# One near-bias table per head, keys and values in reversed token order, four staging buffers

### What does this kernel compute?

```python
def _layernorm(h, axis=-1): ...
h = jnp.einsum('bhid,oi,od->bho', x, weighted_sum, weight)   # 512 image tokens, 256 wide
h = jnp.concatenate([h, txt], axis=1)                         # 128 text tokens: L = 640

# attention, 16 heads of 16
qkv = _layernorm(h) @ w_qkv.T
scores = jnp.einsum('bhqd,bhkd->bhqk', q, k) * D ** -0.5
# buckets depend on (key token - query token) alone; beyond 128 tokens they are constant on each side
scores = scores + rel_bias_table[buckets(mem - ctx)]
attn = jax.nn.softmax(scores, axis=-1)
h = h + einsum('bhqk,bhkd->bhqd', attn, v) @ w_proj.T + b_proj
# then: spiking MLP, state-space layer, ternary MLP
```

### Which lines change?

One strip of 512 numbers per head is written once to DRAM. One table per head, `near`, is read from it with overlapping rows, one load of 768 KB per group of heads, and serves maxima and exponentials alike. For that, keys and values stand in reversed token order: each normalised tile is turned once by the identity (queries) and once by a reversed identity (keys and values), and both results are copied out. The space of `bias_k` holds the reversed features and two more staging buffers for the split, so no block waits for a store. The mixing weights are all made by VectorE, eight products, and TensorE waits for each; two of the four x loads and the load of `wqkv` are issued later; the order of SyncE's issues in attention changes; the absolute values and the extra work of the ternary weights stand two and four exponentials earlier. One-hot constants and buckets stay as they are.

```diff
-COPIES = 32
...
-        skew_k = dram("skew_k", (H, COPIES, STRIP), F32)
-        skew_q = dram("skew_q", (H, COPIES, STRIP), F32)
+        strip_dram = dram("strip_dram", (H, STRIP), F32)
...
-        def near(skew, p0, first, step, n):
-
-            return bass.AP(skew.tensor, first * COPIES * STRIP + P - 1 - p0,
-                           [[STRIP - 1, COPIES], [step * COPIES * STRIP, n], [1, NEAR]])
+        spare = bias_k[:, :, :].rearrange("p h x -> p (h x)")
+        reverse, y_rev = spare[:, 0:P], spare[:, P:P + KC * L].rearrange("p (c t) -> p c t", c=KC)
+        spare_parts = spare[:, P + KC * L:P + KC * L + 3 * L].bitcast(BF16).rearrange("p (u s t) -> p u s t", u=2, s=3)
+
+        near = bias_q[:, NEAR:NEAR + H * BIAS_PITCH].rearrange("p (h x) -> p h x", h=H)[:, :, 0:NEAR]
 
         def load_near(sp, g):
-            for p0 in range(0, P, COPIES):
-                sp.dma_start(bias_q[p0:p0 + COPIES, NEAR:NEAR + H * BIAS_PITCH].rearrange(
-                    "p (h x) -> p h x", h=H)[:, g * HG:(g + 1) * HG, 0:NEAR],
-                    near(skew_q, p0, g * HG, 1, HG)).then_inc(near_in[g], 16)
-                sp.dma_start(bias_k[p0:p0 + COPIES, g * DVE_PER_GROUP:(g + 1) * DVE_PER_GROUP, :],
-                             near(skew_k, p0, DVE_HEADS[g * DVE_PER_GROUP], 1, DVE_PER_GROUP))\
-                  .then_inc(near_in[g], 16)
+            rows = bass.AP(strip_dram.tensor, g * HG * STRIP, [[1, P], [STRIP, HG], [1, NEAR]])
+            sp.dma_start(near[:, g * HG:(g + 1) * HG, :], rows).then_inc(near_in[g], 16)
...
+        Q_PIECES = ([(0, 2 * P)], [(2 * P, 4 * P), (4 * P, L)])
+        K_PIECES = ([(0, P), (3 * P, 4 * P)], [(P, 3 * P), (4 * P, L)])
+        FIRST_TILES = 3
...
         def mix_sync(sp):
-            sp.wait_ge(strips_out, n_strip)
-            for n, skew in enumerate((skew_k, skew_q)):
-                src = strips[:, n * STRIP:(n + 1) * STRIP].unsqueeze(1).to_broadcast([H, COPIES, STRIP])
-                sp.dma_start(skew, src).then_inc(skew_out, 16)
+            for i in range(2, img_tiles):
+                sp.dma_start(xt[:, i, :, :], t["x"][i]).then_inc(x_in[i], 16)
+            sp.wait_ge(skew_out, 16)
+            for g in range(NG):
+                load_near(sp, g)
...
-            sp.wait_ge(skew_out, 32)
-            sp.wait_ge(zeroed, 1 + NG)
-            load_near(sp, 0)
-            for p0 in range(0, P, COPIES):
-                sp.dma_start(near_pe[p0:p0 + COPIES, :, :], near(skew_k, p0, PE_HEADS[0], HG, NG))\
-                  .then_inc(pe_in, 16)
...
         def mix_pe(pe):
             pe.wait_ge(consts_in, 32)
-            for i, (a, n) in enumerate(pieces):
-                if i >= 2:
-                    pe.wait_ge(strips_out, i - 1)
-                pe.matmul(strip_banks[i % 2][:, 0:n], tab, onehot[:, a:a + n], start=True, stop=True)\
-                  .then_inc(strips_full, 1)
+            pe.matmul(strip_bank, tab, onehot[:, 0:STRIP], start=True, stop=True).then_inc(strips_full, 1)
+
+            for c in range(NT):
+                last = pe.matmul(far_bank[:, NT - 1 - c::NT], tab, onehot[:, 2 * STRIP + c::NT],
+                                 start=True, stop=True)
+            last.then_inc(strips_full, 1)
             pe.wait_ge(ident_in, 16)
-            pe.wait_ge(w2_dve, ND // 2 * KC)
-            pe.wait_ge(w2_pool, ND // 2 * KC)
+            pe.wait_ge(reverse_in, 16)
 
             def turn_next(n):
+                i = order[n]
                 pe.wait_ge(norm.normed, n + 1)
-                turn(pe, y_tok, order[n], n, turns, MIX_TURNS)
+                if n >= 2:
+                    pe.wait_ge(reversed_out, n - 1)
+                for c in range(KC):
+                    last = pe.matmul(turn_bank(n)[:, 0, c, :], y_tok[:, i, c * P:(c + 1) * P], ident[:, :],
+                                     start=True, stop=True, is_transpose=True)
+                last.then_inc(turned, 1)
+                for c in range(KC):
+                    last = pe.matmul(turn_bank(n)[:, 1, c, :], y_tok[:, i, c * P:(c + 1) * P], reverse,
+                                     start=True, stop=True)
+                last.then_inc(turned, 1)
...
+                        if n == 1:
+                            pe.wait_ge(w2_ready, c + 1)
...
+            def query_key(u, step):
+                side, c = qk[u]
+                col = side * E + c * P
+                src = y_rev if side else y_ft
+                for lo, hi in (K_PIECES if side else Q_PIECES)[step]:
+                    for k in range(KC):
+                        last = pe.matmul(pair[u][:, lo:hi], wqkv[:, k, col:col + P], src[:, k, lo:hi],
+                                         start=k == 0, stop=k == KC - 1)
+                if step:
+                    last.then_inc(qk_full, 1)
+
             turn_next(NT - 2)
-
-            def query_key(a, z):
-                for u, (side, c) in enumerate(qk):
-                    col = side * E + c * P
-                    for lo, hi in ((a, min(z, 512)), (512, z)):
-                        if lo < hi:
-                            for k in range(KC):
-                                last = pe.matmul(pair[u][:, lo:hi], wqkv[:, k, col:col + P], y_ft[:, k, lo:hi],
-                                                 start=k == 0, stop=k == KC - 1)
-                    if z == L:
-                        last.then_inc(qk_full, 1)
-
             pe.wait_ge(wqkv_ready, 1)
-            pe.wait_ge(turned_out, 1 + FIRST_TOKENS // P)
-            query_key(0, FIRST_TOKENS)
+            pe.wait_ge(turned_out, FIRST_TILES)
+            pe.wait_ge(reversed_out, FIRST_TILES)
+            for u in range(3):
+                query_key(u, 0)
             turn_next(NT - 1)
+            query_key(3, 0)
             pe.wait_ge(turned_out, NT)
-            query_key(FIRST_TOKENS, L)
+            query_key(0, 1)
+            pe.wait_ge(reversed_out, NT)
+            for u in range(1, 4):
+                query_key(u, 1)
...
+            act.dma_start(reverse, bass.AP(t["ident"].tensor, (P + 1) * P // 2 - (P - 1), [[1, P], [1, P]]))\
+               .then_inc(reverse_in, 16)
+            act.dma_start(wqkv[:, :, :], t["wqkv"]).then_inc(wqkv_in, 16)
+            act.preload_act_table_set("natural_log_exp_and_others")
+            act.wait_ge(strips_out, 1)
+            act.dma_start(strip_dram, strips[:, 0:STRIP]).then_inc(skew_out, 16)
...
+            def keep_both(n):
+                i = order[n]
+                act.wait_ge(turned, 2 * n + 2)
+                act.activation(y_ft[:, :, i * P:(i + 1) * P], turn_bank(n)[:, 0, :, :], ACT.Copy)\
+                   .then_inc(turned_out, 1)
+                act.activation(y_rev[:, :, (NT - 1 - i) * P:(NT - i) * P], turn_bank(n)[:, 1, :, :], ACT.Copy)\
+                   .then_inc(reversed_out, 1)
...
-            mix_weights(dve, range(ND // 2), w2_dve)
-            for i, (a, n) in enumerate(pieces):
-                dve.wait_ge(strips_full, i + 1)
-                dve.tensor_copy(strips[:, a:a + n], strip_banks[i % 2][:, 0:n]).then_inc(strips_out, 1)
-            dve.wait_ge(strips_out, len(pieces))
+            dve.wait_ge(mix_in, 32)
+            for d in range(ND):
+                for c in range(KC):
+                    dve.tensor_tensor(w2[:, d * KC + c, :], ws[:, c, :], wd[:, d, :], ALU.mult)\
+                       .then_inc(w2_ready, 1)
+                    if not d and not c:
+                        dve.wait_ge(strips_full, 1)
+                        dve.tensor_copy(strips[:, 0:STRIP], strip_bank).then_inc(strips_out, 1)
+            left = strips[:, STRIP:]
+            dve.wait_ge(strips_full, 2)
+            dve.tensor_copy(left, far_bank).then_inc(strips_out, 1)
+            dve.wait_ge(strips_out, 2)
...
+    part = [part[:, 0], part[:, 1], prep["spare_parts"][:, 0], prep["spare_parts"][:, 1]]
+    near = prep["near"]
...
-    FIRST_EXTRA, ABS_AT = 12, 4
+    FIRST_EXTRA, ABS_AT = 8, 2
...
-            q0, q1 = max(kt - 1, 0) * P, min(kt + 2, tiles) * P
-            return q0, q1, q0 - (kt - 1) * P
+            i = NT - 1 - kt
+            q0, q1 = max(i - 1, 0) * P, min(i + 2, tiles) * P
+            return q0, q1, q0 - (i - 1) * P
...
-            for done in parts_out:
+            for done in parts_out[0:2]:
                 sp.wait_ge(done, 16)
             load(0)
+            sp.dma_start(prep["wfc2"][:, :, :], t["wfc2"]).then_inc(fc_in, 16)
+            load(1)
             store(2)
             store(3)
-            load(1)
-            sp.wait_ge(mix["turned"], NT)
+            sp.dma_start(prep["wpj2"][:, :, :], t["wpj2"]).then_inc(pj_in, 16)
+            sp.wait_ge(mix["turned"], 2 * NT)
             sp.dma_start(prep["uT"], t["uT"]).then_inc(prep["rank_in"], 16)
-            prep["load_near"](sp, 1)
-            for dst, src in ((prep["wfc2"][:, :, :], t["wfc2"]), (prep["wpj2"][:, :, :], t["wpj2"])):
-                sp.dma_start(dst, src).then_inc(mix["ternary_in"], 16)
-            for done in parts_out:
```

(89 more changed lines are left out.)

16 lines of the change are left out of this document (3 added, 13 removed).

### What does the profiler show before the change?

The page is one execution under the profiler, slowest core; times in us unless marked ns, Lnnn a source line. Parts: engine busy times, 40 slices in busy tenths (PEclk is TensorE's granted clock), DMA queues, the critical chain, the costliest instruction groups (busy, mean ns, idle before and its releaser), DMA issues. The chain is left out here.

```text
span 419.7 us, 3870 instructions; the slowest of 8 cores (413.7 to 419.7 us)
## 1 busy us (share of the span) xinstructions
PE 289.2 (69%) x1168; PEld 152.5 (36%) x1168; DVE 231.0 (55%) x531; ACT 154.3 (37%) x316; POOL 213.1 (51%) x171
## 2 busy tenths in 40 slices
PE   0998204927569976887853999756687668646993
PEld 0577202103112322322212788522232223135882
DVE  0863130938732496693620609956597699766200
ACT  1023033103625443747730323227787344103220
POOL 1980003200608999999994125002588679921240
PEclk9999856557967696998995999959689688996998
DMA  7899957894900071060003000000000000000001
GB/s 236 203 99 122 228 128 210 161 246 126 172 22 1 9 136 20 2 237 2 0 0 105 1 0 2 0 16 9 1 2 0 0 0 1 0 1 0 14 12 31
DMA packets 17631, 26.82 MB, mean 64 GB/s; under 512 B 6364, under 2 KB 13452, under 8 KB 17092
## 3 DMA queue, kind: packets, MB, share of 16 engines
q1 hardware_dynamic: 16804, 25.28, 27.0%
q10 hardware_dynamic: 800, 1.23, 1.2%
HBM read 21.61 MB, written 4.96 MB: 63 GB/s over the span
## 5 line engine op out<-in xcount | busy, mean ns | idle before, releaser
L1269 DVE CUSTOM_DVE_ANT_0 psum<-psum,bias_q 128x640 f32<-128x640 f32 x64 | 52.1, 839 | 37.3 <-PE psum L231 26.6
L1372 ACT ACTIVATE arena<-psum 128x512 f32<-128x512 f32 x60 | 34.7, 596 | 36.5 <-DVE psum L1287 31.6
L231 PE MATMUL psum<-arena 114*128 114x512 bf16 (+1 forms) x128 | 35.0, 375 | 18.8 <-DMA arena<-qk_dram 13.5
L1590 PE MATMUL psum<-bias_q,ident 128*128 128x512 f32 x64 | 38.0, 695 | 9.4 <-POOL bias_q L1492 9.0
L1492 POOL TENSOR_TENSOR bias_q<-bias_q 128x512 f32<-128x512 f32 x31 | 39.7, 1297 | 9.0 <-DVE bias_q L1794 9.0
L1287 DVE TENSOR_TENSOR psum<-psum,bias_k 128x256 f32<-128x256 f32 (+2 forms) x60 | 28.2, 473 | 26.4 <-PE psum L1215 26.3
L213 POOL TENSOR_TENSOR arena<-arena 128x256 f32<-128x256 f32 x32 | 20.9, 654 | 41.5 <-ACT arena L206 41.3
L1794 DVE TENSOR_TENSOR_SCAN bias_q<-psum,bias_k 128x512 f32<-128x512 f32 x32 | 38.0, 1211 | 7.2 <-ACT psum L1667 5.0
L1215 PE MATMUL psum<-arena 114*128 114x512 bf16 (+3 forms) x80 | 30.3, 387 | 12.5 <-DVE small L1269 9.0
L1667 ACT ACTIVATE psum<-arena,a_rep 128x512 f32<-128x512 f32 x32 | 22.1, 694 | 14.4 <-DVE bias_q L1794 12.8
L399 PE MATMUL psum<-ident,y_tok 128*128 128x128 f32 x42 | 9.3, 348 | 25.6 <-PEq L86 9.6
(11 more groups left out here) (167 smaller groups left out, 632.4 us busy)
## 6 DMA issues: line engine op xcount, KB each, us to landing
bias_q<-skew_q SPq DMA_DIRECT2D x16, 192.0 KB, 6.4
bias_k<-skew_k SPq DMA_DIRECT2D x16, 144.0 KB, 6.4
arena<-in_x SPq DMA_DIRECT2D x4, 512.0 KB, 10.7
qk_dram<-arena SPq DMA_DIRECT2D x4, 480.0 KB, 11.1
arena<-qk_dram SPq DMA_DIRECT2D x8, 240.0 KB
arena<-qk_dram SPq DMA_DIRECT2D x8, 160.0 KB
skew_k<-arena SPq DMA_DIRECT2D x1, 1024.0 KB, 13.1
skew_q<-arena SPq DMA_DIRECT2D x1, 1024.0 KB, 23.0
```

Source lines behind the costliest of these rows:

```text
L231: last = pe.matmul(out[:, a:min(a + 512, n)], lhsT, rhs[:, a:min(a + 512, n)], start=start, stop=stop)
L1269: dve.tensor_tensor_reduce(out=slot(e)[:, 0:L], in0=slot(e)[:, 0:L], in1=bias_q[:, w0:w0 + L], scale=1.0, scalar=LOWEST, op0=ALU.add, op1= ...
L1372: act.activation(probs[n % NP][:, 0:tokens], slot(e)[:, 0:tokens], ACT.Exp).then_inc(exp_done, 1)
L1590: last = pe.matmul(sum_banks[c][:, 0:n_out], w["ident"][:, :], states_of(u)[:, at], start=n == 0, stop=n == NS - 1)
```

### What were the times without the change?

| what | before |
|---|---|
| time, median of 3 runs | 423.44 us |
| profiled execution, its time / span of its slowest core | 421.48 us / 419.7 us |
| busy over the span: PE, DVE, ACT, POOL | 289.2, 231.0, 154.3, 213.1 us |
| PE busy in 40 to 50, 50 to 60, 60 to 70 us | 4.86, 0.00, 4.43 us |
| PE busy in 80 to 90, 90 to 100 us | 5.45, 4.09 us |
| granted clock of PE from 70 to 100 us | 0.50 |
| DMA, 0 to 130 us | 20.51 MB, mean 158 GB/s |
| DMA `bias_q<-skew_q` + `bias_k<-skew_k` + `late<-skew_k`, 0 to 130 us | 16 x 192 KB, 16 x 144 KB, 4 x 192 KB |

### What was predicted before the run?

Before 120 us the kernel was taken as bound by transfers, not an engine. An earlier first maximum (9 us) plus vanished near-table waits (10.8) minus added work (2.8) gave 17 us gained: 406 us, range 398 to 416.

### Faster or slower?

Change in run time: -2.9%.

The change takes 409.98 us (median, 409.35 to 414.01), the kernel before 423.23 us: ratio 0.9708, 95% interval 0.9654 to 0.9763, about 13 us less. The profiled execution is the longest of its series, 414.01 us. Core 7 set it, and VectorE began there only at 17.7 us, against 11.3 to 14.5 us on the other odd cores.

What follows compares the result with a forecast made beforehand.

Steps and rivals of the forecast that it cites:

- its main reason: Ahead of the first query/key stores: strips written once and 3 MB of tables read instead of about 6, all before the stores.
- the stores leave 2 us earlier and land 2 to 4 us sooner: First query/key stores: about 2 us earlier out, 2 to 4 us sooner landed, so stack loads start near 53 us.
- 10 us from the stack load to the first maximum: Stack loads before the first maximum: given 10 us, so the first maximum starts near 63 us, 9 us gained.
- the waits for near tables, 10.8 us, vanish: Maxima: two waits for a near table go, 10.8 us in all, 8.2 of them at the start of group 1.
- 2.3 us for the second turning and 0.5 us for the later start of mixing: Costs: five tiles turned again and copied, 2.3 us; mixing waiting on reversed identity and one engine's eight products, about 0.5 us.
- the four staging buffers are worth nothing on the path: Third block's split: four buffers remove its 13.55 us wait, which lies beside the transfer and is worth nothing more.
- behind 120 us everything moves earlier together and the gain is kept: After 120 us: TensorE, VectorE and GpSimd hardly wait for transfers, move earlier together and keep the gain to the end.
- The fear: Strips' overlapping rows arrive slowly, stores wait behind four tables, exponentials held back some 25 us, ending at 431 us; slower 0.04.
- the sum: Whole kernel: 9 us for the first maximum plus 10.8 us of table waits minus 2.8 us of costs, 17 us.
- the 17 forecast: Whole kernel: total gain of 17 us, kept to the end, for 406 us.

### Why was the prediction right, and where its steps missed?

The prediction, 406 us in a range of 398 to 416, held the measured 410.0 us, and its main reason stands: the queue is clear when the first query/key blocks are stored. That is the main cause of the measured gain. Before the change, the near tables left only when two writes of 1 MB had landed, 23 to 24 us after the issue of the second, and the store stood right behind these tables. Now the tables leave at 19 to 25 us, behind a write of 32 KB. The stretch from the first split of a query block into its bf16 parts to the first row maximum fell from 33.5 to 25.6 us on even cores and from 33.4 to 26.2 us on odd ones.

Two experiments bear this out. With 2 MB of further reads put behind the tables, that stretch was back at 33.7 and 33.0 us, and the kernel took 415.5 us, 5.5 us more than the change. With the tables issued directly ahead of the stores, 10 us before them, the store landed after 9.5 us instead of 5.2, the stretch took 30.0 and 31.6 us, and the kernel took 414.1 us. So 4 to 5.5 of the 13 us are shown by experiment to hang on what stands ahead of the store. The rest is read from the traces: the vanished waits for near tables were not tried alone.

- Forecast: the stores leave 2 us earlier and land 2 to 4 us sooner, so that the loads of the stack start near 53 us. Measured on core 4: relative to the split they leave 5.4 us earlier, and they land 5.5 us sooner after their issue; both were sized too small. But the split itself came 4.6 us later, so the stores left 0.9 us earlier by the clock, and the loads started at 52.2 us, close to the forecast because these errors offset each other.
- Forecast: 10 us from the stack load to the first maximum, and so a first maximum near 63 us, 9 us gained. Measured: 16.9 us from load to matmul (13.5 before), first maximum's matmul at 69.1 us, 3.1 us gained on core 4. This is the term that was sized most wrongly: nothing in the change made this load shorter, and the kernel before already showed 13.5 us. Now 1 MB of ternary weights (`wfc`), the load of the next slot and two stores stand right behind it; no run took them away, so that they are what made it longer is not shown. By the Trainium skill (DMA: Bandwidth & Descriptors, "Why a DMA increments its semaphore by 16 and not by 1") a transfer is spread over as many of the 16 engines as divide the slowest dimension of both sides; four of the six loads of a group have 3 or 2 there on the DRAM side, so by an estimate from that rule 800 of the group's 960 KB go through two or three engines. No run here isolates that; it would say why such a load stays slow when the others are gone.
- Forecast: the waits for near tables, 10.8 us, vanish. They did. On core 4 the stretch from the first maximum to the first exponential became 8.6 us shorter; on core 1 only 3.9 us, where VectorE had waited 3.9 us for a table before the change, and not 8.2. An odd core has 20 maxima in the first group of heads instead of 16, which would give the next table more time to land.
- Forecast: 2.3 us for the second turning and 0.5 us for the later start of mixing. Measured on core 4: mixing starts 2.9 us later and the first split comes 4.6 us later, 3.4 us on the mean of the even cores. On core 0 the first mixing matmul waits 6.03 us for the reversed identity, a load that stands behind the branch and lands late. This term was too small, by 0.6 us on that mean and by 1.8 us on core 4. On odd cores the first split came 1.3 us earlier.
- Forecast: the four staging buffers are worth nothing on the path. That held: with two buffers the changed kernel took 409.3 us, as with four within the noise, and the wait came back with 1.4 us only.
- Forecast: behind 120 us everything moves earlier together and the gain is kept. This step failed, in both directions. On even core 4 GpSimd's ternary weights had ended 6.4 us after the last exponential and held up the next stage; with their extra work placed earlier TensorE is idle for 1.1 us there instead of 9.8. On odd core 1 the same placement cost 3.6 us between the first and the last exponential. With it undone, even cores took 402.7 us instead of 397.5 and odd ones 402.6 instead of 405.4, and the kernel 408.4, which is not clear of the noise.
- The fear, a slower kernel by 128 overlapping rows that arrive slowly: it did not come. On core 4 the four table loads landed 13.2 us after their issue (median), and the last had been issued 21.7 us ahead of the first store.
- What the sum left out altogether: it was made for one core, an even one, as the slowest. Even cores gained about 23 us, more than the 17 forecast; odd cores gained 11, and the kernel's gain of 13 us ends where they take over. Part of the odd cores' gain is yet another thing: with x tiles 2 and 3 and `wqkv` loaded later, and nothing else changed, the odd cores of the kernel before ended 3.2 us sooner, and the kernel took 0.27% less, with an interval that reaches no difference.

So the mechanism ahead of the first maximum was right, and that the total came within 4 us is partly luck. A first maximum 6 us later than forecast on core 4 and a limit set by the odd cores were balanced in part by about 8 us at the turn into the next stage of the even cores and by the earlier start of the odd ones, none of which the sum had.

### What carries over to other kernels?

Sum a change up for each role of a program and not for the slowest core alone: here the slowest core changed its role, and 23 us gained on the even cores were worth 13 us to the kernel. Ask of each transfer whether it is still under way, or still being issued, when the critical one is due: tables that left 19 us ahead of the store were free, the same tables 10 us ahead cost 4 us, and 2 MB more in front of a small transfer that the store waits for cost 5.5 us. When work of an engine off the path is moved earlier, look for the wait at the end of the stage that it frees and for the buffer wait at its new place that it makes.

### What did the runs show of the hardware?

The odd cores, whose program is the second branch, start their first work late, and earlier when less data was issued ahead of the branch. In the kernel before, core 1 shows 8 packets of instruction queues in its first 20 us and core 0 none; its VectorE starts at 18.9 us, that of core 0 at 8.3 us. With 1.8 MB of loads moved behind the branch and nothing else changed it starts at 14.3 us; the mean of the four odd cores went from 17.7 to 13.9 us. In the changed kernel it starts at 11.3 us, but on core 7 at 17.7 us, so single starts scatter widely. The Trainium skill (Runtime: NRT & Kernel Launch, "Instruction fetch mechanics") says that a taken branch outside the pages at hand forces a DMA fetch before execution goes on; the trace agrees in that only the odd cores show such packets then. That the fetch shares the engines with the data loads ahead of it would explain the earlier start, but is not shown by itself.

The issue of a transfer can be the cost itself: 0.43 us for most single ones on SyncE, but on core 4 of the changed kernel 2.7 us for the two stores at 47 us and 9.4 us for the next two. Where four further loads of 512 KB were added right behind the 3 MB of tables, their issue took 10.0 us. During that time SyncE issues nothing else, and small transfers in the program behind it come late.

Rows that overlap showed no penalty large enough to matter here: 768 KB read as 128 shifted rows for each of four heads from strips of 2 KB landed after 9.6 us on core 7 and 13.2 us on core 4 (medians of four such loads queued one behind the other). The same load without overlap was not run.
